# Perceiver block on one core: new turn orders for the two streams, and the second vector transpose of the triangular inverse written contiguously

## The chip, the cores and the metric

The kernel runs on one NeuronCore of a Trainium2 chip. The metric is the device time of one execution, in microseconds (us). Before the change, three runs took 708.41, 710.17 and 711.63 us, so the median is 710.17 us. The execution that the profiler recorded is the one of 711.63 us; its span in the trace is 709.8 us.

## The reference, cut to what matters

A batch of 64 sequences of 32 tokens with 128 features goes through three residual blocks. All arithmetic is float32.

```python
x = x + L0_xattn(layernorm(x), ctx_1024, ...)   # causal self attention, attention over 257 context rows, MLP of 512
x = x + L0_attn(layernorm(x), ...)              # L=2 layers: delta-rule attention (H=8, DK=16, T=64 steps), gated MLP of 352
x = x + L0_ffn(layernorm(x), ...)               # 32 experts of width 64, top 8 of 32 by group, and one shared expert pair

# delta-rule attention, per batch and head, over the time steps
def step(S, inps):
    qi, ki, vi, bi = inps
    pred = einsum('bhkv,bhk->bhv', S, ki)
    S = S + bi[..., None, None] * ki[..., :, None] * (vi - pred)[..., None, :]
    return (S, einsum('bhkv,bhk->bhv', S, qi))
```

The kernel computes the recurrence without a loop over time. It builds the Gram matrices of the keys, cuts 64 steps into four chunks of 16, inverts each unit triangular 16x16 system, and applies the inverses with matmuls.

## The kernel before, in words

The tokens fill 16 column tiles of 128x128. They are split into two streams, A (`pr` = 0) and B (`pr` = 1), and each stream has two groups of four tiles (`u` = 0 and 1, `g = pr * 2 + u`). Stream A owns four PSUM banks, stream B the other four.

The order of all work is written out by hand in two strings. `XTURNS` (line 81) orders the cross-attention phase: each letter takes the next stage of the list `CROSS` for that stream. `TURNS` (lines 87 to 89) does the same for the rest. `XSTEPS` and `STEPS` are the resulting lists, and every engine (TensorE, ScalarE, GpSimd, VectorE, and SyncE for some stages) walks through the same list and issues its own part of each stage. So each engine executes in the order of the list, and waits on semaphores for the parts of other engines. An instruction that waits holds back everything that stands behind it on its engine.

Stages of the cross phase: `st0`, `nm0` (layernorm), `sas`, `sap`, `sar` (self attention: scores, probabilities, residual and statistics), `nm1`, `c0` to `c9` (attention over the context; score of tile n, transpose of tile n-1, output of tile n-2), `cr0`, `cr1` (residual after each half), `nm2`, `up0`, `up1`, `dn` (MLP), `nm3`. SyncE loads the context in two halves of eight ring slots; the second half (stream B) goes into the slots that A has released. After `nm3`, the residual goes through DRAM (`x_mid`, lines 413 and 417) and comes home turned.

Stages of the rest, for each of two layers: `n1`, `tr`, `pj0`, `pj1` (projections, line 606), `sq`, `rs`, `kq` (head norms), `kt0`, `gram0` to `gram3` (lines 565 and 1275), `ext` (chunks gathered, line 1282), `inv0` to `inv3` (inverse of both groups, on VectorE), `lout` (ScalarE spreads the inverses out, line 863), `ah0`, `ah1` (inverses applied, line 579), `wt`, `s1`, `p1` to `s3`, `p3` (lines 647, 657), `o` (line 668), `onorm` (VectorE), `otr`, `wo`, `n2`, `mtr`, `gu0` to `gu2` (gated MLP, lines 694 and 697), `down` (line 703). Then `fin`, and routing: `eln`, `etr`, `elog`, `ro0`, `ro1`, `ro2`, `ec`. The expert phase has 34 steps for each stream, `x0` and `x1` with index -1 (the shared expert) to 15; each is a gate matmul (line 731), an up matmul (736) and the down matmul of the expert before (741), 128x512 each.

The inverse works lane by lane. `inv0` transposes 32x32 blocks so that rows of a system lie in partitions' free dimension (line 1292), and at the end of `inv3` the transpose of line 1304 brings the result into `back`, 128x1024 float32. Its output is written as `"p (n r) -> p r n"`, with a step of 16 elements (64 bytes) from one element to the next. `lout` then reads `back` with `r` innermost: contiguous.

Copies of ScalarE are recorded on line 759 (a helper), transposes of TensorE on line 469, or on 612 and 615.

Of the kernel before, what the change touches and what calls it, by code (L numbers as in the profile page):

```python
# [27 lines left out]
NB = GT * H  # L28
C16, NC = 16, T // 16
# [23 lines left out]
class Steps:  # L53
# [19 lines left out]
    def end(self):  # L73
# [4 lines left out]

CROSS = ["st0", "nm0", "sas", "sap", "sar", "nm1", "c0", "c1", "c2", "c3", "c4", "c5", "cr0", "c6", "c7", "c8", "c9", "cr1",
         "nm2", "up0", "up1", "dn", "nm3"]  # L80
XTURNS = "BBAABAABABAAAAAAABAAAABABABABBBAABBBBBBABABBBB"
PREP = ["n1", "tr", "pj0", "pj1", "sq", "rs", "kq", "kt0"]
SOLVE = ["gram0", "gram1", "gram2", "gram3", "ext", "lin", "inv0", "inv1", "inv2", "inv3", "lout", "ah0", "ah1", "wt",
         "s1", "p1", "s2", "p2", "s3", "p3", "o", "onorm"]
OUT = ["otr", "wo", "n2", "mtr", "gu0", "gu1", "gu2", "down"]
ROUTE = ["eln", "etr", "elog", "ro0", "ro1", "ro2", "ec"]
TURNS = ("AAABBAABAABBABAAABABAAABBAABABABBBABABAAAAAAAABBABABAAABBABAABAABBABABAAABAABAABAABAABAABBABABABB"
         "BABBBBBAAABAAAABBABABBBBAABAABAABAAAABABABBBBABABBBBAAABABABABABBABBAAABAABAABABABBAAAAABAAAABAAA"
         "BABABBBBABBBBBBBBABABABBAABBBBBABABBBBBABBBBBABBABBB")


def cross_schedule():

    streams = [iter(CROSS), iter(CROSS)]
    return [(next(streams["AB".index(turn)]), "AB".index(turn)) for turn in XTURNS]

# [4 lines left out]
def schedule():  # L101
# [7 lines left out]
    streams = [iter(stages), iter(stages)]  # L109
    return [(*next(streams["AB".index(turn)]), "AB".index(turn)) for turn in TURNS]  # L110

# [4 lines left out]
def perceiver(nc, x, ctx_t, ctx_z, ctx_last, rows, cols, w1, w2, wqkvb, wo, wgu, wd, gate_t, gate_bias,  # L116
              we_gate, we_up, we_down, sh_gate, sh_up, sh_down, ident_in, causal_in, spread_in, before_in, out):
    with ExitStack() as stack:
# [3 lines left out]
        def sem(name):  # L122
            return stack.enter_context(nc.semaphore(name))
# [69 lines left out]
        r = [yr[g][:, GT:2 * GT, :] for g in range(NG)]  # L193
# [49 lines left out]
        XL = [take((NU * NB * C16,)) for pr in range(2)]  # L243
# [5 lines left out]
        back = [work[pr * NU + 1] for pr in range(2)]  # L249
# [62 lines left out]
        l_inv = sem("l_inv")  # L312
# [50 lines left out]
        def nth(kind, p):  # L363

            return int(kind[1]) * (NPAIR + 1) + p + 1
# [391 lines left out]
        def _(act):  # L757
# [6 lines left out]
            for kind, pr in XSTEPS:  # L764
                bank = 4 * pr
                if kind[0] == "c" and kind[1] != "r" and int(kind[1:]) < NT:
                    n = int(kind[1:])
# [51 lines left out]
            for kind, l, pr in STEPS:  # L819
                pi = l * 2 + pr  # L820
                for u in range(NU):
# [36 lines left out]
                             GA[g].rearrange("p (n c) -> p n c", c=T)[:, :, 0:C16], chunk[0]).then_inc(s_ext0[u], 1)  # L858
                    elif kind == "lout":
                        act.wait_ge(l_inv, pi + 1)  # L860
                        lanes = back[pr].rearrange("p (n r) -> p n r", r=C16)[:, u * NB:(u + 1) * NB, :]
                        for j in range(NC):
                            last = copy(TT[g].rearrange("p (n c) -> p n c", c=T)[:, :, j * C16:(j + 1) * C16], lanes, chunk[j])
                        last.then_inc(l_out[u], 1)
# [25 lines left out]
                    elif kind[:2] == "gu":  # L890
                        c = int(kind[2])
# [19 lines left out]
                    elif kind in ("x0", "x1") and u == int(kind[1]):  # L911
                        p, n = l, nth(kind, l)
# [98 lines left out]
        def _(dve):  # L1011
# [84 lines left out]
            for kind, pr in XSTEPS:  # L1096
                bank = 4 * pr
                if kind[0] == "c" and kind[1] != "r":
                    n = int(kind[1:])
# [5 lines left out]
                if kind in ("cr0", "cr1"):  # L1105
                    u = int(kind[2])
# [6 lines left out]
                    for jj in range(GT):  # L1113
                        n = u * GT + jj
# [6 lines left out]
                    for jj in range(GT):  # L1121
                        n = u * GT + jj
# [83 lines left out]
            for kind, l, pr in STEPS:  # L1206
# [20 lines left out]
                for u in range(NU):  # L1227
# [58 lines left out]
                    elif kind[:3] == "inv" and u == 0:  # L1286
# [13 lines left out]
                        if part == len(PIVOTS) - 1:  # L1300
                            for j in range(NC):
                                last = dve.memset(XL[pr][:, j * C16:j * C16 + (C16 - 1) * (T + 1) + 1:T + 1], 1.0)
                            st.after(last)
                            dve.transpose(back[pr].rearrange("p (n r) -> p r n", r=C16),
                                          XL[pr].rearrange("p (r c) -> p r c", r=C16)).then_inc(l_inv, 1)
                    elif kind in ("s1", "s2", "s3"):
                        dve.wait_ge(s_s[u], pi * 3 + int(kind[1]))
                        states = psum[:, bank * 512:(bank + 2) * 512].rearrange("p (b n) -> p b n", b=2)[:, :, 0:GT * HQ]
# [3 lines left out]
                    elif kind in ("p1", "p2", "p3"):  # L1312
                        c = int(kind[1])
# [16 lines left out]
                    elif kind[:2] == "gu":  # L1330
                        c = int(kind[2])
# [17 lines left out]
                    elif kind in ("x0", "x1") and u == int(kind[1]):  # L1349
                        p, n = l, nth(kind, l)  # L1350
# [99 lines left out]
```

## Time and profile before

| | |
|---|---|
| median of three runs | 710.17 us (708.41 to 711.63) |
| profiled execution | 711.63 us, span 709.8 us |
| TensorE matmul busy | 574.2 us, 81% of the span |
| VectorE busy | 446.3 us, 63% |
| ScalarE busy | 255.2 us, 36% |
| GpSimd busy | 106.6 us, 15% |
| mean granted TensorE clock | 0.855 of full |

Busy time is the time in which an engine's instructions execute. In the rows of slices each digit is the busy share of one fortieth of the span (17.7 us) in tenths, 9 for 90% or more; PEclk is the granted TensorE clock in tenths.

### The profile page before, as it was taken

The page shows a single profiled execution, that of the slowest core. Times are in us where ns is not written, and L with a number is a line of the kernel's source. Part 1 is how long each engine was busy: PE and PEld are TensorE (multiplying, and loading weights), DVE is VectorE, ACT ScalarE, POOL GpSimd, SP SyncE. Part 2 cuts the span into 40 slices and gives each one's busy share as a digit, 9 for nine tenths or more (in the row PEclk, how much of TensorE's full clock was granted, in tenths as well). Part 3 has the DMA queues.
Part 4 walks back from the last instruction along what each step waited for, and adds up shares of the span by engine and source line. Part 5 has one row for each costly group of instructions (what it writes and reads, how often), then busy time and mean ns, then how long its engine had stood idle before and what let it go on. Part 6 is the DMA issues. An engine that isn't in the chain of part 4 may idle for free.

```text
span 709.8 us, 15631 instructions
## 1 busy us (share of the span) xinstructions
PE 574.2 (81%) x6608; PEld 379.0 (53%) x6608; DVE 446.3 (63%) x1103; ACT 255.2 (36%) x571; POOL 106.6 (15%) x148
## 2 busy tenths in 40 slices
PE   1576992578679899895688969888996889999995
PEld 0433472357569876673467945784463434444442
DVE  3853388697995535678637675676447765555553
ACT  1265650274241442553373224434322322222221
POOL 2255463440000011202120010201011000000000
PEclk9967997675555789997999558998999999999999
DMA  8998002100000000000000050002121325442232
GB/s 334 312 301 306 2 1 60 60 1 1 3 2 4 3 1 3 3 2 0 1 2 4 3 188 2 3 4 67 30 62 57 89 77 128 117 116 75 82 81 44
DMA packets 19078, 46.68 MB, mean 66 GB/s; under 512 B 3809, under 2 KB 8545, under 8 KB 18753
## 3 DMA queue, kind: packets, MB, share of 16 engines
q1 hardware_dynamic: 18368, 45.43, 21.2%
q8 instruction: 52, 0.85, 0.5%
q10 hardware_dynamic: 640, 0.26, 0.2%
q14 instruction: 18, 0.14, 0.1%
HBM read 43.32 MB, written 2.36 MB: 64 GB/s over the span
## 4 chain that ended last, share of the span: by engine, by line
PE 57%; DVE 25%; ACT 7%; POOL 4%; SPq 2%; issue 2%; DMA 2%; DVEq 0%; POOLq 0%
PE psum L736 7%; PE psum L741 7%; PE psum L731 7%; PE psum L565 4%; PE psum L579 3%; PE psum L469 3%; PE psum L694 3%; PE psum L697 3%; ACT arena L759 3%; POOL rstd L939 2%; PE psum L657 2%; PE psum L606 2%; SPq L413 2%; PE psum L668 2%; PE psum L647 2%
## 5 line engine op out<-in xcount | busy, mean ns | idle before, releaser
L918 ACT ACTIVATE arena<-psum 128x512 f32<-128x512 f32 x68 | 40.6, 597 | 127.3 <-PE psum L731 113.7
L1359 DVE TENSOR_TENSOR arena<-psum,arena 128x512 f32<-128x512 f32 x64 | 44.2, 691 | 56.9 <-PE psum L736 56.1
L741 PE MATMUL psum<-arena,wed_sb 128*128 128x512 f32 x128 | 66.3, 600 | 0.0
L759 ACT ACTIVATE arena<-psum 128x512 f32<-128x512 f32 (+1 forms) x72 | 34.3, 501 | 66.1 <-PE psum L565 47.4
L565 PE MATMUL psum<-arena 32*64 32x128 f32 x1024 | 47.6, 358 | 10.5 <-DVE XA L1275 6.7
L1364 DVE TENSOR_TENSOR arena<-arena 128x512 f32<-128x512 f32 x64 | 44.3, 693 | 14.1 <-PE psum L741 12.8
L938 POOL TENSOR_TENSOR ve<-ss,eps_rms 128x4 f32<-128x4 f32 x16 | 4.6, 286 | 310.5 <-ACT yr L810 192.2
L565 PEld LDWEIGHTS psum<-arena 32*64 32x64 f32 x1024 | 42.0, 184 | 15.1 <-DVE XA L1275 8.1
L469 PE MATMUL psum<-ident,yn 128*128 128x128 f32 x72 | 16.3, 388 | 38.2 <-DVE yn L1024 21.4
L736 PE MATMUL psum<-yT,weu_sb 128*128 128x512 f32 x68 | 35.7, 607 | 7.0 <-DVE arena L1359 5.0
L741 PEld LDWEIGHTS psum<-arena,wed_sb 128*128 128x128 f32 x128 | 24.5, 192 | 31.2 <-issue 21.7
L939 POOL TENSOR_TENSOR rstd<-ve,neg_half 128x4 f32<-128x4 f32 x32 | 35.7, 1115 | 2.5
L731 PE MATMUL psum<-yT,weg_sb 128*128 128x512 f32 x68 | 35.1, 598 | 0.0
L731 PE MATMUL psum<-w_sb,weg_sb 128*128 128x512 f32 x68 | 34.7, 592 | 0.0
L736 PE MATMUL psum<-w_sb,weu_sb 128*128 128x512 f32 x68 | 34.7, 592 | 0.0
L469 PEld LDWEIGHTS psum<-ident,yn 128*128 128x128 f32 x72 | 12.0, 199 | 42.0 <-DVE yn L1024 22.0
L469 PE MATMUL psum<-ident,act_o 128*128 128x128 f32 x72 | 12.3, 307 | 19.0 <-DVE act_o L1030 13.4
L736 PEld LDWEIGHTS psum<-yT,weu_sb 128*128 128x128 f32 x68 | 12.6, 190 | 24.8 <-issue 14.5
L579 PE MATMUL psum<-wed_sb,arena 64*64 64x32 f32 x512 | 21.5, 255 | 5.0 <-ACT arena L759 5.0
L579 PEld LDWEIGHTS psum<-wed_sb,arena 64*64 64x64 f32 x512 | 21.3, 179 | 5.9 <-ACT arena L759 5.4
L759 ACT ACTIVATE yT<-psum,colv 128x512 f32<-128x512 f32 x12 | 8.0, 686 | 43.9 <-PE psum L469 43.9
L703 PEld LDWEIGHTS psum<-wd_sb,arena 128*128 128x128 f32 (+1 forms) x192 | 21.9, 191 | 3.3 <-DVE arena L1334 2.8
(284 smaller groups left out, 1200.7 us busy)
## 6 DMA issues: line engine op xcount, KB each, us to landing
arena<-shares SPq DMA_DIRECT2D x64, 256.0 KB, 4.0
arena<-in_ctx_t SPq DMA_DIRECT2D x16, 514.0 KB, 7.3
arena<-in_ctx_z SPq DMA_DIRECT2D x16, 512.0 KB, 8.5
XA<-in_x SPq DMA_DIRECT2D x1, 1024.0 KB, 4.9
zlast<-in_ctx_last SPq DMA_DIRECT2D x4, 256.0 KB, 16.0
X<-x_mid SPq DMA_DIRECT2D x2, 512.0 KB, 4.5
weg_sb<-in_we_gate SPq DMA_DIRECT2D x2, 512.0 KB, 6.1
weu_sb<-in_we_up SPq DMA_DIRECT2D x2, 512.0 KB, 7.1
```

What stands on the lines that cost most here:

```text
L469: last = pe.transpose(bank[:, jj * D:(jj + 1) * D], src[u][:, jj, :], ident[:, :])
L565: last = pe.matmul(banks[bank + hh][s2 * T:(s2 + 1) * T, m * D:(m + 1) * D].rearrange("p (c q) -> p c q", c=2), KT[g][par][rows_, c0:c0 + ...
L579: last = pe.matmul(two_parts(bank[rows_, :], t % 2, h), lhs[rows_, n * T:(n + 1) * T], two_parts(rhs[rows_, :], t, h), start=True, stop=True)
L703: last = pe.matmul(b0[:, jj * D:(jj + 1) * D], hm[g][0:fn, c, jj * D:(jj + 1) * D], wd_sb[0:fn, l, c, :], start=(c == 0), stop=(c == 2))
L731: pe.matmul(banks[4 * pr + 2 * (n % 2)], weg_sb[:, w, :], yT[g][:, :], start=True, stop=True).then_inc(x_gate[pr], 1)
L736: pe.matmul(x1, weu_sb[:, w, :], yT[g][:, :], start=True, stop=True).then_inc(x_up[pr], 1)
L741: pe.matmul(x3, wed_sb[:, (p - 1) % (NPAIR + 1), :], act_a[pr], start=(p == 0), stop=False, skip_group_check=True).then_inc(x_down[pr], 1)
L759: return act.activation(out_, in_, ACT.Copy, scale=scale)
L918: act.activation(act_g[pr], banks[4 * pr + 2 * (n % 2)], ACT.Silu).then_inc(x_silu[pr], 1)
L939: pool.tensor_tensor(rstd[u][:, 0:n], v, neg_half[:, 0:n], ALU.pow).then_inc(done, 1)
L1359: dve.tensor_tensor(act_gu[pr], banks[4 * pr + 1], act_g[pr], ALU.mult).then_inc(x_gu[pr], 1)
L1364: dve.tensor_tensor(act_a[pr], share[pr][k % 2][:, (p % PER) * GW:(p % PER + 1) * GW], act_gu[pr], ALU.mult).then_inc(x_a[pr], 1)
```

## The change

Two strings of turns are replaced, and the layout of `back` is turned from `(n r)` to `(r n)`. The transpose of line 1304 then writes contiguously, and the four copies of each `lout` read with a step of 64 elements (256 bytes) from one element to the next.

```diff
-XTURNS = "BBAABAABABAAAAAAABAAAABABABABBBAABBBBBBABABBBB"
+XTURNS = "AABAABABBABAAAAAABABABABAABABBAABBBABBBABABBBB"
...
-TURNS = ("AAABBAABAABBABAAABABAAABBAABABABBBABABAAAAAAAABBABABAAABBABAABAABBABABAAABAABAABAABAABAABBABABABB"
-         "BABBBBBAAABAAAABBABABBBBAABAABAABAAAABABABBBBABABBBBAAABABABABABBABBAAABAABAABABABBAAAAABAAAABAAA"
-         "BABABBBBABBBBBBBBABABABBAABBBBBABABBBBBABBBBBABBABBB")
+TURNS = ("AABAABAABABAABBAABABABAABBAABAABABBAABBAABAAAAAAABBABABAABBABABAABABABAABAABABABBBABABABABAABAABAB"
+         "ABBABAAABBAABAABABABABABABABABABABABABAAABBBBBBBBABAAABBABBABBBBBABABBBAABAAABAABABABBBABBAABBA"
+         "BBBABAABABBBAABABABAAABBBAABAABAABBBABABBBABBAABBBABAB")
...
-                        lanes = back[pr].rearrange("p (n r) -> p n r", r=C16)[:, u * NB:(u + 1) * NB, :]
+                        lanes = back[pr].rearrange("p (r n) -> p n r", r=C16)[:, u * NB:(u + 1) * NB, :]
...
-                            dve.transpose(back[pr].rearrange("p (n r) -> p r n", r=C16),
-                                          XL[pr].rearrange("p (r c) -> p r c", r=C16)).then_inc(l_inv, 1)
+                            dve.transpose(back[pr], XL[pr]).then_inc(l_inv, 1)
```

Written out, with a small a or b for the stream, the lists change as follows.

- Cross phase, before: bst0 bnm0 ast0 anm0 bsas asas asap bsap asar bsar anm1 ac0..ac5 bnm1 acr0 ac6 ac7 ac8 bc0 ac9 bc1 acr1 bc2 anm2 bc3 bc4 bc5 aup0 aup1 bcr0 bc6 bc7 bc8 bc9 bcr1 adn bnm2 anm3 bup0 bup1 bdn bnm3.
- Cross phase, after: ast0 anm0 bst0 asas asap bnm0 asar bsas bsap anm1 bsar ac0..ac5 bnm1 acr0 bc0 ac6 bc1 ac7 bc2 ac8 ac9 bc3 acr1 bc4 bc5 anm2 aup0 bcr0 bc6 bc7 aup1 bc8 bc9 bcr1, and the rest as before.
- First solve, before: alout binv0 aah0 binv1 aah1 awt (as1 to ap3) binv2 binv3 ao blout aonorm bah0 aotr awo. After: alout aah0 aah1 awt binv0 binv1 (as1 to ap3) ao binv2 binv3 aonorm blout aotr bah0 awo.
- Between the layers, before: bo ars akq bonorm akt agram0 botr agram1 agram2 bwo agram3 aext bn2 ainv0 bmtr bgu0 ainv1 bgu1 ainv2 bgu2 ainv3 bdown bn1 btr alout bpj0 bpj1 bsq brs bkq aah0 aah1. After: bo ars bonorm akq botr bwo bn2 akt bmtr agram0 bgu0 agram1 bgu1 agram2 bgu2 agram3 aext bdown ainv0 bn1 ainv1 btr ainv2 bpj0 bpj1 ainv3 bsq alout aah0 aah1 brs bkq.
- Late, before: stream A's routing (aro0 aro1 aro2) precedes bonorm, and A's first expert steps stand among botr, bwo, bgu0 to bgu2 and bdown. After: bo aeln bonorm aetr aelog aro0 botr bwo aro1 bn2 bmtr aro2 bgu0 bgu1 bgu2 bdown bfin aec beln ax0(-1) betr belog bro0 ax0(0) ax0(1) bro1 ax0(2) to ax0(4) bro2 ..., so no expert step of A stands before bdown.

## Rows read from the trace of the kernel before

**Rows 1.** The page: busy time of each engine; busy tenths of PE in 40 slices.
```profile
PE 574.2 (81%) x6608; PEld 379.0 (53%) x6608; DVE 446.3 (63%) x1103; ACT 255.2 (36%) x571; POOL 106.6 (15%) x148
PE   1576992578679899895688969888996889999995
```

**Rows 2.** Windows: length, busy PE, PEld, DVE, ACT, POOL, clock, DMA share, GB/s.
```profile
40.00:60.00 20.00, 16.64 (x216) 8.97 (x215) 8.68 (x25) 10.99 (x33) 11.09 (x12) 0.77 0.94 330
...
400.00:420.00 20.00, 17.00 (x240) 14.61 (x239) 16.32 (x37) 3.56 (x6) 0.00 (x0) 0.50 0.31 95
480.00:580.00 100.00, 86.63 (x276) 42.79 (x277) 62.32 (x152) 31.18 (x74) 8.77 (x12) 0.95 0.23 62
```

**Rows 3.** Timeline of DVE, opening: start, duration, line, tiles [idle before <-releaser].
```profile
21.94 0.29 DVE L1141 TENSOR_TENSOR wed_sb<-psum,causal 128x128 f32<-128x128 f32 x1 [1.82 <-PE psum L526]
...
38.74 0.42 DVE L1102 TENSOR_REDUCE nmax<-psum 128x1 f32<-128x257 f32 x1 [1.06 <-PE psum L486]
```

**Rows 4.** Timeline of PE, cross phase: transposes of nm2, then A's up.
```profile
67.14 1.11 PE L469 MATMUL psum<-ident,yn 128*128 128x128 f32 x4 [4.48 <-ACT yn L782]
...
75.74 7.51 PE L544 MATMUL psum<-yT,w_sb 128*128 128x512 f32 x16
```

**Rows 5.** Timeline of SP's queue: last large weight, then the residual leaves.
```profile
25.05 1.08 SPq L406 DMA_DIRECT2D wd_sb<-in_wd  x1
...
107.17 15.54 SPq L413 DMA_DIRECT2D x_mid<-XA  x24
```

**Rows 6.** DMA issues by line: size of one, median us to landing.
```profile
wd_sb<-in_wd SPq DMA_DIRECT2D x1, 384.0 KB, 18.9
```

**Rows 7.** Groups by line and shape: count, busy us, mean ns, idle before.
```profile
L1304 DVE STREAM_TRANSPOSE yr<-mid 128x1024 f32<-128x1024 f32 x2 | 3.8, 1922 | 0.1
...
L1089 DVE TENSOR_TENSOR s<-p1T,p 128x128 f32<-128x128 f32 x12 | 3.5, 292 | 0.4
...
L1341 DVE TENSOR_TENSOR yn<-yn,rowv 128x512 f32<-128x512 f32 x2 | 1.4, 692 | 0.1
...
L1147 DVE STREAM_TRANSPOSE p1T<-p 128x128 f32<-128x128 f32 x2 | 0.6, 308 | 0.0
```

**Rows 8.** Timeline of DVE, first inverse: first and last pivot, 56 elements each.
```profile
184.45 0.26 DVE L1297 TENSOR_TENSOR rowv<-mid 128x56 f32<-128x56 f32 x1
...
197.34 0.22 DVE L1297 TENSOR_TENSOR rowv<-mid 128x56 f32<-128x56 f32 x1
```

**Rows 9.** Timeline of ACT: the eight copies of the first `lout`.
```profile
200.02 5.02 ACT L759 ACTIVATE arena<-yr,small 128x512 f32<-128x512 f32 x8 [0.45 <-DVE yr L1304]
```

**Rows 10.** Timeline of PE: inverses applied, s1, the last of o, p1.
```profile
202.64 13.87 PE L579 MATMUL psum<-wed_sb,arena 64*64 64x32 f32 x256 [4.95 <-ACT arena L759]
...
363.59 7.66 PE L579 MATMUL psum<-wed_sb,arena 64*64 64x32 f32 x256
...
376.77 1.16 PE L647 MATMUL psum<-arena,pc 16*64 16x64 f32 x64
...
404.88 7.02 PE L668 MATMUL psum<-arena,weu_sb 64*64 64x32 f32 x128
...
458.65 1.77 PE L657 MATMUL psum<-arena,pcT 64*64 64x64 f32 x64 [2.71 <-DVE arena L1309]
...
473.67 3.90 PE L668 MATMUL psum<-arena,zlast 64*64 64x32 f32 x128
```

**Rows 11.** Timeline of PE, late: gates of A, B's down, B's first gate.
```profile
487.71 1.02 PE L731 MATMUL psum<-yT,weg_sb 128*128 128x512 f32 x2
...
519.28 5.52 PE L703 MATMUL psum<-wd_sb,arena 128*128 128x128 f32 x48
524.63 1.02 PE L731 MATMUL psum<-yT,weg_sb 128*128 128x512 f32 x2
...
527.21 1.02 PE L731 MATMUL psum<-yT,weg_sb 128*128 128x512 f32 x2
...
586.06 1.02 PE L731 MATMUL psum<-w_sb,weg_sb 128*128 128x512 f32 x2
```

More of the change, by code:

```diff
@@ L86 @@
 ROUTE = ["eln", "etr", "elog", "ro0", "ro1", "ro2", "ec"]
-TURNS = ("AAABBAABAABBABAAABABAAABBAABABABBBABABAAAAAAAABBABABAAABBABAABAABBABABAAABAABAABAABAABAABBABABABB"
-         "BABBBBBAAABAAAABBABABBBBAABAABAABAAAABABABBBBABABBBBAAABABABABABBABBAAABAABAABABABBAAAAABAAAABAAA"
-         "BABABBBBABBBBBBBBABABABBAABBBBBABABBBBBABBBBBABBABBB")
+TURNS = ("AABAABAABAABBAABABABAABBAABAABABBAABAABBAAAAAAABBABABAABBABABAABABABAABAABABABBBABABABABAABAABAB"
+         "ABBABAAABBAABAABABABABABABABABABABABABAAABBBBBBBBBABAAABBABBABBBBBABABBBAABAAABAABABABBBABBAABBA"
+         "BBBABAABABBBAABABABAAABBBAABAABAABBBABABBBABBAABBBABAB")
 def cross_schedule():
```

## The prediction, on record before the result was known

> **What bounds the kernel now.** The page first. TensorE is busy in 81% of the span, VectorE in 63%; from the 27th slice on TensorE's digits are 8s and 9s, and before that they are mixed [rows 1]. So the last third is bound by TensorE's own work: a transfer or a vector instruction saved there is worth nothing, and only idle time of TensorE counts. Everywhere else the two streams wait for each other in the order of the lists, and the reader is to see in the timelines which engine stood idle and who ended it. The windows show a second quantity, the granted clock. In 400 to 420 us TensorE is busy for 17 of 20 us with the clock at 0.50, the lower of its two levels (1.2 against 2.4 GHz) [rows 2]; the same 256 small matmuls of line 579 take 13.87 us at 202 us and 7.66 us at 363 us [rows 10]. Before the slow ones TensorE had been idle for 4.95 us behind a long row of equally small Gram matmuls; before the fast ones it had run the 128-row projections. A reordering can therefore cost or give several microseconds by the clock alone.
>
> The sum is made against the profiled execution, 711.63 us (span 709.8, 1.8 around it). The median of the three runs is 1.46 lower.
>
> **The opening.** VectorE is the long pole until the first context score. In the trace it waits twice: 1.82 us for the first self-attention scores, because statistics and norms of both streams stand ahead of them, and 1.06 us for the first context score [rows 3]. In the new list A's scores run on TensorE while VectorE does bst0 and bnm0, and bsar runs while A's nm1 does; both waits go, so the first context maximum comes 2.9 us earlier. The next gap is TensorE's 4.48 us before the nm2 transposes [rows 4], where only bc2 stood beside A's residual, statistics and norm. Now bc3, bc4 and bc5 stand there too. They need stream B's context, slots 0 to 5. The last weights were issued at 25.05 and land 18.9 us later, at 44 [rows 5, 6]; then six pairs of 1.05 MB at 330 GB/s [rows 2] take 19 us, so bc5 starts at 63 at the earliest. Behind it stand about 2 us of bc5, ScalarE's norm of nm2 (3.2), the transposes and the copy: A's up starts at about 71 in place of 75.74 [rows 4]. That is -4.8. Behind it the order is nearly the same, and the end of the phase, where SyncE's queue issues the residual at 107.17 [rows 5], moves with it. Ends: nothing if the data land later, and -7.4 (2.9 + 4.48) if they land earlier. I take -4.8.
>
> **The transpose.** Four instructions of 1024 elements at 1.92 us. An elementwise operation costs (692 - 292) / 384 = 1.04 ns an element and 0.16 us fixed; the contiguous transpose of 128 elements takes 0.308 us [rows 7]. At 1.04 ns the 1024 elements take 1.07 + 0.17 = 1.24 us, 0.68 less. That the step is what costs shows in the pivots: 56 elements picked 64 bytes apart take 0.26 us, the last pivot's 56 take 0.22 [rows 8], which is 0.7 ns an element, and 0.68 / 1024 is 0.66. If the rate is not of the layout, the saving is 0; if all is, 4 x 0.68 = 2.7. The Vector Engine (DVE) Microarchitecture Reference of the Trainium skill, section 3.8, says that the transpose is pipelined for one element per cycle and lane; by it all four would save that 0.68, and at 1.92 this trace shows no contiguous one of this size.
>
> Of the four, the first can give at most 0.45, since ScalarE stands idle only for that long before the copies [rows 9]; together with the earlier `asq` on ScalarE I put 0.5 there. The second and third lie on the chain: 0.9 and 0.7. The fourth is hidden behind stream A's MLP. Sum -2.1, ends 0 and -2.7.
>
> **The copies of lout.** 32 copies of 512 elements, eight in 5.02 us, so 0.63 each, now read 256 bytes apart. No row has ScalarE reading so. I take 0 (the nearest rows of that engine read runs). The other end is VectorE's 0.66 ns on each of 512 elements, 0.34 a copy: four copies stand before the first matmul of each `ah`, four times, so +5.4.
>
> **First solve.** aonorm now precedes blout on ScalarE and aotr precedes bah0 on TensorE. TensorE then waits for onorm on VectorE (about 2.8 us) where it had waited about as long for the copies of blout: 0.
>
> **Between the layers.** bonorm goes ahead of akq on VectorE: A's Gram matmuls start some 10 us later, B's MLP 10 us earlier, and the two interleave. Counting the instructions of both through, A's `lout` on ScalarE, now behind bsq, lets aah0 begin at 365.6 in place of 363.59 [rows 10]: +2. If TensorE's idle time before it drops the clock, the 7.66 become 13.87: +6.2 more, the upper end. In return bkq no longer precedes A's s1: TensorE finished `ah` at 371.2 and `wt` needs 1.2, yet s1 began at 376.77 [rows 10]. 3.1 of that goes. And B's p1 had waited 2.71 for VectorE, which did A's eln first [rows 10]; now eln comes after `o`. So B's `o`, over at 477.6 [rows 10], is over 5.8 - 2 earlier. A's own `o` in layer 1 ran at the low clock, 7.02 for 128 matmuls against B's 3.90 [rows 10]: between 0 and -6.2, since more large matmuls precede it now; half, -3. B's end of `o` relative to before: -6.8 (477.6 to 470.8).
>
> **Late.** From B's `o` to the end of B's down before: 477.6 to 524.63, 47 us, filled with seven expert steps of A (gates from 487.71, a step is 527.21 - 524.63 = 2.58 us) [rows 11]. After: without them, but with A's three routing parts on VectorE, I count 36 (1.3 copies and squares, 4.8 norm, 3.3 ro0, wo, 5.5 ro1, n2, mtr: 18.4; then 17.6 for gu and down). B's down thus ends at 470.8 + 36 = 506.8. But now no expert step has been done. Before, the span ended 123.7 after B's first gate at 586.06 [rows 11], which had 44 of 68 steps before it. After, B's routing takes about 43.6 us behind its down: final norm, statistics, norm, transposes, logits and sigmoid 14.5, ro0 3.3, a step held up behind it 3.7, ro1 5.5, by when 3.5 steps of A are done; then 5.5 steps (14.2), 1.5 of idle time at ro2 and 0.9 for ec. With nine steps of A done by then, 59 x 2.58 = 152.2 remain, and the same tail, 123.7 - 44 x 2.58 = 10.2: end = 506.8 + 43.6 + 152.2 + 10.2 = 712.8, against 709.8: +3.0 net of everything since 363.
>
> **Sum.** -4.8 (opening) - 2.1 (transpose) + 3.0 (solve and late) = -3.9: 707.7, in terms of the median 706.3. The +3.0 has ends: -7 if all clocks turn out well and TensorE's 13.4 idle microseconds in 480 to 580 [rows 2] shrink by a third, and +12 if the small matmuls of B's solve, `ah` and `o`, fall to the low clock (3.85 and 7.8 more).
>
> **Rivals.**
> - Slower, 718. The expert steps were what kept TensorE busy and its clock up in B's tail. Place: from A's aah0 to B's down. Without them `bah` and B's `o` run at 0.50 as A's did (+11.7 over the forecast). It decides once B's down ends after about 510. For it: the 0.50 window, [rows 2]; against: B's `o` ran fast before, with no expert step ahead of it. Chance 0.23.
> - No change from the order, 709: what the opening gives is paid back late (+3 more) and only the transpose is left. For it: saturation at the end; against: the opening's waits are plain. Chance 0.14.
> - The copies pay for the stride, 711.5 (706.3 + 5.4). For it: VectorE's pivots; against: nothing seen on ScalarE. Chance 0.10. SBUF, State Buffer, in the Trainium skill (Specifications) states that at least two accesses to a 16-byte line are needed for full bandwidth, which would charge these reads; the 0.66 ns of VectorE agrees.
> - The transpose is not cheaper, 708.4: inside the forecast's own range.
> - Much faster, 698: the data of B's context land early (-2.6) and the late part gives another 6. Chance 0.06.
>
> **Numbers.** Forecast 706, chance 0.47, its own range 701 to 711. Range for 8 in 10: 696 to 717, which leaves out the worst of the clock case. A change under 0.5% (3.6 us) can't be told from none. Faster than 706.6: 0.40 of the forecast's 0.47 plus 0.06, 0.46. Within: 0.07 of the forecast, 0.14, and 0.08 of the stride case, 0.29. Slower: the rest, 0.25.
>
> **What would show it.** The DMA issue of line 413 at about 102 in place of 107.17; line 1304 at 1.24 us; copies of `lout` at 0.63 each; aah0 8 us (not 14) long and starting 5 earlier than 365.6; B's down over at about 502; idle time of TensorE between A's first gate and the third part of B's routing. Wrong would be: SyncE's issue unmoved, copies of 0.95, line 579 and 668 of layer 1 at the low clock, or a B tail (o to down) longer than 40 us.

## The result and the profile after

The kernel after takes 730.49 us (median of four runs, 728.17 to 731.55) against 709.98 us for the kernel before on the same chip (708.41 to 711.63): 1.028 times as long, interval 1.025 to 1.032. Forecast were 706.3 us and a range of 696 to 717. The profiled execution after has a span of 725.2 us, 15.4 longer than before. One program's executions differ in their mean granted TensorE clock and, with it, by up to 20 us, so the medians below are over all executions, while the ratios leave the slowest out on both sides and are not given where only one is left.

The page of the kernel after (busy time by engine, PE's busy tenths and its clock in 40 slices of 18.1 us):

```profile
PE 582.2 (80%) x6608; PEld 387.7 (53%) x6608; DVE 446.4 (62%) x1103; ACT 269.7 (37%) x571; POOL 105.2 (15%) x148
PE   2787970877598899787589768996688999999994
...
PEclk9888995775557599889657977898979999999998
```

Against [rows 1], ScalarE is busy for 14.5 us more, TensorE for 8.0 more with the same 6608 matmuls, VectorE for as long as before to 0.1. The first is the copies. The second goes with the clock: its mean is 0.834 in this profile and was 0.855 in the one before.

The groups by line and shape, kernel after (count, busy us, mean ns, idle before), and behind them the copies of the kernel before. They answer [rows 7] and [rows 9]:

```profile
L1304 DVE STREAM_TRANSPOSE yr<-mid 128x1024 f32<-128x1024 f32 x2 | 2.5, 1245 | 0.1
...
L759 ACT ACTIVATE arena<-yr,small 128x512 f32<-128x512 f32 x16 | 17.3, 1178 | 0.0
L759 ACT ACTIVATE arena<-pcT,small 128x512 f32<-128x512 f32 x16 | 17.2, 1157 | 0.4 <-DVE pcT L1304 0.4
```

```profile
L759 ACT ACTIVATE arena<-yr,small 128x512 f32<-128x512 f32 x16 | 10.0, 708 | 0.5 <-DVE yr L1304 0.5
L759 ACT ACTIVATE arena<-pcT,small 128x512 f32<-128x512 f32 x16 | 10.0, 707 | 19.1 <-DVE pcT L1304 19.1
```

The transpose fell from 1922 to 1245 ns, 0.68 us four times. Each of the 32 copies (eight in each of the four `lout`, four for each group) rose from 708 to 1157 or 1178 ns: 0.46 us more, or 0.9 ns for each of its 512 elements, 14.5 us in all on ScalarE.

SyncE's queue, one wait of TensorE in the cross phase, and ScalarE's first eight copies, kernel after; they answer [rows 5] (107.17) and [rows 9] (5.02 us for eight). The first line is the issue of the first load of B's context:

```profile
37.61 0.33 SPq L398 DMA_DIRECT2D arena<-in_ctx_t  x1
...
60.12 0.64 PE L486 MATMUL psum<-arena,wed_sb 128*32 128x257 f32 x8 [0.94 <-DMA arena<-in_ctx_z]
...
66.85 5.63 PE L544 MATMUL psum<-yT,w_sb 128*128 128x512 f32 x8
...
100.02 5.14 SPq L413 DMA_DIRECT2D x_mid<-XA  x8
191.50 8.69 ACT L759 ACTIVATE arena<-yr,small 128x512 f32<-128x512 f32 x8
```

In the kernel before, that first load was issued at 43.26:

```profile
43.26 0.33 SPq L398 DMA_DIRECT2D arena<-in_ctx_t  x1
```

TensorE's timeline after: line 579 is `ah`, 668 `o`, 703 `down`, 731 an expert's gate. It answers [rows 10] and [rows 11]:

```profile
195.91 3.62 PE L579 MATMUL psum<-wed_sb,arena 64*64 64x32 f32 x64 [6.20 <-ACT arena L759]
200.23 10.45 PE L579 MATMUL psum<-wed_sb,arena 64*64 64x32 f32 x192 [0.69 <-ACT arena L759]
...
364.88 3.62 PE L579 MATMUL psum<-wed_sb,arena 64*64 64x32 f32 x64 [7.10 <-ACT arena L759]
369.18 10.45 PE L579 MATMUL psum<-wed_sb,arena 64*64 64x32 f32 x192 [0.68 <-ACT arena L759]
402.19 3.92 PE L668 MATMUL psum<-arena,weg_sb 64*64 64x32 f32 x128
...
437.51 2.06 PE L579 MATMUL psum<-mid,arena 64*64 64x32 f32 x64 [0.97 <-ACT arena L759]
441.74 3.62 PE L579 MATMUL psum<-mid,arena 64*64 64x32 f32 x64 [2.17 <-ACT arena L759]
...
476.49 3.90 PE L668 MATMUL psum<-arena,zlast 64*64 64x32 f32 x128
...
510.48 5.52 PE L703 MATMUL psum<-wd_sb,arena 128*128 128x128 f32 x48
519.05 1.12 PE L731 MATMUL psum<-yT,weg_sb 128*128 128x512 f32 x2 [2.17 <-ACT yr L759]
...
560.83 1.02 PE L731 MATMUL psum<-w_sb,weg_sb 128*128 128x512 f32 x2
```

The reader is to see three things. `ah` of line 579 is broken in pieces, with waits for line 759 in front of every piece shown: TensorE eats the inverses faster than ScalarE now spreads them out. A's `ah` of layer 1 ran in one piece of 7.66 us at 363.59 [rows 10]; now it is over at 379.6, 8.4 later, and all of it is at the lower clock. B's `down` is over at 516.0, earlier than the 524.8 of [rows 11], and the end is still 15.4 later, since no expert step stands before it.

Three of the windows before, for the kernel after; they answer [rows 2]:

```profile
40.00:60.00 20.00, 15.76 (x232) 8.62 (x224) 11.70 (x37) 11.32 (x34) 6.62 (x8) 0.83 1.02 391
400.00:420.00 20.00, 15.59 (x350) 13.94 (x349) 17.30 (x36) 6.25 (x10) 0.00 (x0) 0.91 0.41 128
480.00:580.00 100.00, 80.85 (x285) 44.62 (x282) 62.63 (x181) 33.03 (x77) 8.14 (x12) 0.88 0.23 56
```

The low stretch of 400 to 420 is gone (0.91 against 0.50): A's `o` runs at 3.9 us a half in place of 7.0. In 480 to 580 TensorE is idle for 19.2 us in place of 13.4, at a clock of 0.88 in place of 0.95. In 40 to 60 the DMA moved 391 GB/s in place of 330: the loads of B's context start 5.65 us earlier, so more of them lie in this window.

### The profile page after: what moved, and what is told of

Its sections match the earlier page's. It is cut to its first block, busy times and chain, and to the rows that moved or that the text cites. A ratio compares the mean times of both kernels' runs of the same rounds, so it can differ in the third digit from the quotient of the medians.

```text
span 725.2 us, 15630 instructions
## 1 busy us (share of the span) xinstructions
PE 582.2 (80%) x6608; PEld 387.7 (53%) x6608; DVE 446.4 (62%) x1103; ACT 269.7 (37%) x571; POOL 105.2 (15%) x148
## 4 chain that ended last, share of the span: by engine, by line
PE 60%; DVE 21%; ACT 9%; POOL 3%; SPq 2%; issue 2%; DMA 1%; DVEq 0%; POOLq 0%
PE psum L736 8%; PE psum L731 8%; PE psum L741 7%; PE psum L579 5%; ACT arena L759 4%; PE psum L606 4%; PE psum L668 3%; PE psum L694 3%; PE psum L565 3%; PE psum L697 3%; PE psum L703 2%; PE psum L657 2%; PE psum L647 2%; POOL rstd L939 2%; SPq L413 2%
## 5 line engine op out<-in xcount | busy, mean ns | idle before, releaser
L565 PE MATMUL psum<-arena 32*64 32x128 f32 x1024 | 44.1, 331 | 11.5 <-DVE XA L1275 6.8
L1363 DVE TENSOR_TENSOR arena<-arena 128x512 f32<-128x512 f32 x64 | 44.3, 692 | 13.6 <-PE psum L741 13.6
L565 PEld LDWEIGHTS psum<-arena 32*64 32x64 f32 x1024 | 38.0, 167 | 17.9 <-DVE XA L1275 7.8
L579 PE MATMUL psum<-wed_sb,arena 64*64 64x32 f32 x512 | 28.2, 291 | 14.7 <-ACT arena L759 14.7
L469 PE MATMUL psum<-ident,act_o 128*128 128x128 f32 x72 | 15.1, 368 | 29.8 <-DVE act_o L1030 17.7
L579 PEld LDWEIGHTS psum<-wed_sb,arena 64*64 64x64 f32 x512 | 27.6, 222 | 16.0 <-ACT arena L759 16.0
L939 POOL TENSOR_TENSOR rstd<-ve,neg_half 128x4 f32<-128x4 f32 x32 | 34.1, 1067 | 2.5
L1308 DVE TENSOR_TENSOR arena<-psum,small 128x512 f32<-128x512 f32 x24 | 16.0, 688 | 26.6 <-PE psum L647 26.5
L469 PEld LDWEIGHTS psum<-ident,act_o 128*128 128x128 f32 x72 | 11.6, 190 | 33.8 <-DVE act_o L1030 18.5
```

The lines of the kernel that those rows point to most:

```text
L469: last = pe.transpose(bank[:, jj * D:(jj + 1) * D], src[u][:, jj, :], ident[:, :])
L565: last = pe.matmul(banks[bank + hh][s2 * T:(s2 + 1) * T, m * D:(m + 1) * D].rearrange("p (c q) -> p c q", c=2), KT[g][par][rows_, c0:c0 + ...
L579: last = pe.matmul(two_parts(bank[rows_, :], t % 2, h), lhs[rows_, n * T:(n + 1) * T], two_parts(rhs[rows_, :], t, h), start=True, stop=True)
L939: pool.tensor_tensor(rstd[u][:, 0:n], v, neg_half[:, 0:n], ALU.pow).then_inc(done, 1)
L1363: dve.tensor_tensor(act_a[pr], share[pr][k % 2][:, (p % PER) * GW:(p % PER + 1) * GW], act_gu[pr], ALU.mult).then_inc(x_a[pr], 1)
```

## The experiments

"Old" and "new" lists are those of before and after. Ratios are against the kernel before on the same chip and in the same session, where its medians were 706.5 to 708.2 us. The first two lines of the new `TURNS`, as the section on the change prints them, have slips (98 and 95 letters). The kernel ran with 96 letters in each:

```python
TURNS = ("AABAABAABAABBAABABABAABBAABAABABBAABAABBAAAAAAABBABABAABBABABAABABABAABAABABABBBABABABABAABAABAB"
         "ABBABAAABBAABAABABABABABABABABABABABABAAABBBBBBBBBABAAABBABBABBBBBABABBBAABAAABAABABABBBABBAABBA"
         "BBBABAABABBBAABABABAAABBBAABAABAABBBABABBBABBAABBBABAB")
```

**One part alone.** Layout alone, both orders alone, `XTURNS` alone.

```diff
# e_layout: lists old
+ lanes = back[pr].rearrange("p (r n) -> p n r", r=C16)[:, u * NB:(u + 1) * NB, :]
+ dve.transpose(back[pr], XL[pr]).then_inc(l_inv, 1)
# e_order: layout old
+ XTURNS = new; TURNS = new
# e_cross: layout and TURNS old
+ XTURNS = new
```

> The kernel before with the new layout alone: line 1304 writes contiguously, lout reads 256 bytes apart; both strings of turns as before. The changed kernel shows 1.245 us for the transpose (0.67 less) and 8.7 us for the eight copies of lout (5.0 before). Theory S (the stride is a small part): each of the four inverses loses half of 3.7 us ahead of the first ah, less 0.67, where ScalarE is on the path: +1.2 for the first and second, less for the others, so +3 to +5 us, about 714. Rival theory L (the layout is the main cause, through the clock as well): +12 us or more, over 721. Third possibility (copies hidden): within 0.5% of before.

> Both new orders, old layout of back. Theory O (the order between first solve and expert phase costs most): 719 to 723 us, since the layout gives back only 4 to 8 of the 20 lost. Rival L (layout is the main cause, the order is neutral or better): 703 to 708. With e_cross at 703 the difference is the price of TURNS alone.

> The kernel before with the new order of the cross phase alone. In the changed kernel the issue of line 413 starts at 100.02 instead of 107.17 us. If that gain lives to the end, 703 us (-7.15). Rival: part is given back because the clock of the later small matmuls, or the data of the residual, take another course: 706 or more.

| | median us | ratio, interval | profiled span, clock |
|---|---|---|---|
| e_layout | 734.29 | 1.033, 1.024 to 1.042 | 732.3, 0.815 |
| e_order | 722.38 | 1.015, 1.006 to 1.025 | 720.9, 0.835 |
| e_cross | 704.51 | 0.996, 0.993 to 1.000 | 711.6, 0.834 |

The layout by itself is slower, by as much as the whole change: the intervals of the two ratios overlap. Both orders together are slower too, by about 1.5%, and `XTURNS` alone is not, so the new `TURNS` costs something, though it was not run without the new `XTURNS`. The timeline of TensorE with the layout alone:

```profile
199.79 3.62 PE L579 MATMUL psum<-wed_sb,arena 64*64 64x32 f32 x64 [6.21 <-ACT arena L759]
204.07 10.45 PE L579 MATMUL psum<-wed_sb,arena 64*64 64x32 f32 x192 [0.66 <-ACT arena L759]
...
406.97 7.04 PE L668 MATMUL psum<-arena,weg_sb 64*64 64x32 f32 x128
413.82 7.02 PE L668 MATMUL psum<-arena,weu_sb 64*64 64x32 f32 x128
...
455.12 2.06 PE L579 MATMUL psum<-mid,arena 64*64 64x32 f32 x64
459.08 10.45 PE L579 MATMUL psum<-mid,arena 64*64 64x32 f32 x192 [1.90 <-ACT arena L759]
```

B's `ah` of layer 1, one piece of 7.66 us at 445.77 in the kernel before, waits in the middle for a copy, and behind that wait the other 192 records run at the lower clock: 4.0 + 10.45 us. (The program issues 128 small matmuls for one `ah`, and the trace has 256 records of them, two for each.) The old lists hid the old copies; they do not hide these.

With both orders and the old layout:

```profile
359.26 13.87 PE L579 MATMUL psum<-wed_sb,arena 64*64 64x32 f32 x256 [5.30 <-ACT arena L759]
395.76 3.92 PE L668 MATMUL psum<-arena,weg_sb 64*64 64x32 f32 x128
...
459.92 7.04 PE L668 MATMUL psum<-arena,XA 64*64 64x32 f32 x128
466.77 7.02 PE L668 MATMUL psum<-arena,zlast 64*64 64x32 f32 x128
```

**Does ScalarE pay for the step, or for reading?** `back` stays contiguous for the transpose, each copy reads runs and writes with the step of 256 bytes.

```diff
- lanes = back[pr].rearrange("p (n r) -> p n r", r=C16)[:, u * NB:(u + 1) * NB, :]
- last = copy(TT[g].rearrange("p (n c) -> p n c", c=T)[:, :, j * C16:(j + 1) * C16], lanes, chunk[j])
+ lanes = back[pr].rearrange("p (r n) -> p r n", r=C16)[:, :, u * NB:(u + 1) * NB]
+ last = copy(TT[g].rearrange("p (n c) -> p c n", c=T)[:, j * C16:(j + 1) * C16, :], lanes, chunk[j])
```

> The kernel before with back contiguous (transpose at 1.245 us), but lout reads it in runs of 32 contiguous elements and writes its output 256 bytes apart. If ScalarE pays for the address step in any direction, its copies are 1.1 to 1.2 us each and the time is that of e_layout. If only reads pay, the copies stay at 0.63 to 0.71 and the time is 708 us, 2 less than before.

It took 722.06 us, ratio 1.011 (1.004 to 1.019). The copies in its groups:

```profile
L759 ACT ACTIVATE arena<-pcT,small 128x512 f32<-128x512 f32 x16 | 15.5, 1136 | 18.5 <-DVE pcT L1304 18.5
L759 ACT ACTIVATE arena<-yr,small 128x512 f32<-128x512 f32 x16 | 15.4, 1134 | 0.0
```

1135 ns against 707: the step costs ScalarE about the same whether it reads or writes with it. The time of the kernel was expected to be that of e_layout and is 12 us less (5 by the fit below); the reason stays open.

**Which part of TURNS.** Both lists have done the same steps at 57 (B's `wt` of layer 0), 77 (A's `akq` and B's `onorm`, layer 1 ahead) and 137 (A's `fin`, B's `ah0` of layer 1), so they can be joined there. All five with `XTURNS` new and the old layout.

```diff
# e_late
+ TURNS = old[:137] + new[137:]
# e_early
+ TURNS = new[:137] + old[137:]
# e_first
+ TURNS = new[:77] + old[77:]
# e_s1
+ TURNS = new[:57] + old[57:]
# e_mid
+ TURNS = old[:57] + new[57:137] + old[137:]
```

> The complement: the new XTURNS, the old layout, the old TURNS up to step 137 and the new ones behind it. Theory 1 (late part): 716 to 722, B's down ends about 510, B's first expert gate about 45 us behind it, no expert step of A before that down. Theory 2 (between the solves): 703 to 707, and aah0 of layer 1 at 7.66 us as in the kernel before.

> The kernel before with the new XTURNS, the old layout, and the new TURNS only up to step 137 (where both lists have done the same steps of A and B: up to A's down, final norm and B's ah0 in layer 1), the old list behind it. Reference: the new XTURNS alone 704.5, both new lists with the old layout 722.4. Theory 1, the loss of the list lies in its late part (B's tail without expert steps, as the kernel after shows 35.6 + 44.8 us in which no expert step of A is done): this one is 700 to 706, B's o ends at 474 or earlier and the expert steps of A stand beside B's tail again. Theory 2, the loss lies between the solves, in the low clock of A's aah0 (13.87 us in place of 7.66) and what follows: 714 to 722, with line 579 of layer 1 at 13.87 and B's o at 7.0 a half.

> The new XTURNS, the old layout, the new TURNS up to step 77 alone (first solve, and B's onorm ahead of A's akq), the old list behind it. Both theories: 703 to 707, the first solve was forecast to change nothing. If bonorm ahead of akq is what costs, A's Gram matmuls of layer 1 start up to 10 us later and it is 710 to 714.

> The new XTURNS, the old layout, the new TURNS up to step 57 only (A's aonorm, aotr ahead of B's lout and ah0 in the first solve), the old list behind. At a mean clock of 0.855 the executions so far come to a span of 702.4 with the new XTURNS alone and 710.3 with the new list up to step 77. Theory 1, the first solve is what costs: about 709 at that clock, B's aah0 (A's ah0 of layer 1) starts 7 us later than the 356.1 of the old list. Theory 2, bonorm ahead of akq is what costs: 703, A's ah0 of layer 1 at 357 to 359, if the clock rises in the first solve as it does in the kernel before.

> The new XTURNS, the old layout, the new TURNS from step 57 to 137 alone (B's onorm, otr, MLP interleaved with A's Gram matmuls, B's k_q behind A's ah), the old list before and behind. Theory, the interleave between the layers delays A's ah0 by some 10 us and gives the same back in A's solve, and nothing more: A's ah0 of layer 1 at 359 to 361, B's o over at 473 to 476, span 702 to 706 at a clock of 0.855. Rival, it is a gain of its own: below 700.

| | median us | ratio, interval | profiled span, clock |
|---|---|---|---|
| e_late | 719.06 | 1.010, 1.001 to 1.020 | 715.4, 0.831 |
| e_early | 716.10 | 1.009, 1.004 to 1.014 | 715.9, 0.838 |
| e_first | 727.90 | not given | 726.3, 0.821 |
| e_s1 | 715.36 | 1.012, 1.005 to 1.019 | 714.2, 0.834 |
| e_mid | 714.01 | 1.008, 1.002 to 1.013 | 716.2, 0.837 |

Neither theory of the first pair held alone: against `XTURNS` alone, at equal clock by the fit below, the late half costs about 4 us and the early half about 7, but both together (e_order) only 8, so they do not simply add. TensorE's timeline, first with the old list up to 137 (e_late), then with the new one (e_early):

```profile
356.10 7.66 PE L579 MATMUL psum<-wed_sb,arena 64*64 64x32 f32 x256
396.02 7.04 PE L668 MATMUL psum<-arena,weg_sb 64*64 64x32 f32 x128
...
438.42 5.52 PE L703 MATMUL psum<-wd_sb,arena 128*128 128x128 f32 x48
...
466.48 3.90 PE L668 MATMUL psum<-arena,zlast 64*64 64x32 f32 x128
```

```profile
366.24 13.87 PE L579 MATMUL psum<-wed_sb,arena 64*64 64x32 f32 x256 [5.31 <-ACT arena L759]
402.75 3.92 PE L668 MATMUL psum<-arena,weg_sb 64*64 64x32 f32 x128
...
445.07 5.52 PE L703 MATMUL psum<-wd_sb,arena 128*128 128x128 f32 x48
...
477.71 3.90 PE L668 MATMUL psum<-arena,zlast 64*64 64x32 f32 x128
```

Up to the end of A's `ah` the new list is 16.3 us behind (380.1 against 363.8): 10.1 of a later start and 6.2 of clock. Not all of the 10.1 is the order. At the end of B's `o` of layer 0 e_early is 6.4 behind already (299.1 against 292.7), where A's `o` of layer 0 had run at 7.04 us a half in place of 3.92:

```profile
221.56 7.04 PE L668 MATMUL psum<-arena,weg_sb 64*64 64x32 f32 x128
```

In e_order, which has the same list as e_early up to 137, that `o` ran at 3.92 and A's `ah` of layer 1 began at 359.26. Against e_late (356.10) the order thus delays the start by about 3, less against two of the three profiles of `XTURNS` alone (357.82 and 358.44), and 6.2 more is `ah` itself at the lower clock. A's solve gives this back: in e_early A's `o` begins 36.5 us after the start of `ah`, not 39.9, and ends 7.7 after that, not 13.9, so that it is over at 410.4 against 409.9. In e_order it is over at 403.6. Behind it B's `lin` and first `inv` stand after A's `o`, and B's `lout` and `ah0` ahead of A's `down`. There A's `down` is 6.6 later in e_early than in e_late and B's `o` 11.2, but in e_order A's `down` begins when that of e_late does (438.29, 438.42) and B's `o` is over 3.4 later. So these milestones depend on the execution's clock as much as on the list.

e_first was expected at 703 to 714 and took 727.9. It has B's `onorm` ahead of A's `kq` but not the interleave behind it, and A's `ah` of layer 1 began at 372.31, against 358.59 in e_s1. Of these 13.7 us, 8.1 stand already at the end of B's `o` of layer 0 (299.9 against 291.7), where A's `o` ran at the lower clock (below); 5.6 come behind. With the interleave they do not come: from the end of that `o` to A's `ah` it is 72.5 us in e_first, 67.1 in e_early and 66.9 in e_s1.

**Can the clock be held up?** First: 12 matmuls of 512 columns in the wait ahead of A's `ah` in layer 1, in e_order. Second: one such matmul behind each eight small ones (16 records) in the first half of A's `ah` in layer 0, in e_cross. Nothing reads them.

```diff
# e_fill, in kind "a", for half 0, u 0, layer 1, stream A
+ pe.wait_ge(g_diag[u], pi * 4 + 4)
+ dense(b0, 12)
  pe.wait_ge(l_out[u], pi + 1)
# e_mix, in blocks(), for half 0, layer 0, stream A
+ if spare is not None and n % 4 == 3:
+     dense(spare, 1)
```

> Both new lists, the old layout, and 12 matmuls of 512 columns (nothing reads them) on TensorE in the 5.3 us in which it waits for ScalarE's copies of lout ahead of A's ah0 in layer 1. Reference without them 722.4, line 579 there 13.87 us in one row. Theory clock, the small matmuls are slow because of what TensorE did before: line 579 takes 7.7 to 10, A's o stays at 3.9 a half, and the end comes 3 to 6 us earlier, 716 to 719. Rival, the low clock comes from the small matmuls themselves, whatever stood before: line 579 stays at 13.87 and the time is 722 to 724.

> The new XTURNS alone, and in the first half of A's ah of layer 0 a matmul of 512 columns (nothing reads it) behind each eight of the small ones, eight in all. Without them those 256 small matmuls take 13.87 us at 0.50 in every profile so far. If small matmuls alone keep the clock down: the second half of ah runs at 27 ns a matmul, 3.5 to 4 us in place of 6.9, A's o at 3.9 a half, and the time falls 2 to 5 us, 700 to 702. If the clock stays at 0.50 whatever is mixed in: the eight cost 0.45 each, +3.6, about 708.

e_fill took 716.77 us (ratio 1.013, 1.007 to 1.019), e_mix 716.44 (1.000, 0.992 to 1.008, from two of its ten executions; the other eight took 715 to 723 us at mean clocks of 0.825 to 0.844). Their timelines, in this order:

```profile
360.85 2.75 PE L586 MATMUL psum<-spread 96*128 96x512 bf16 x12
366.32 13.01 PE L579 MATMUL psum<-wed_sb,arena 64*64 64x32 f32 x256 [2.71 <-ACT arena L762]
```

```profile
195.10 0.61 PE L588 MATMUL psum<-spread 96*128 96x512 bf16 x1
195.64 1.07 PE L579 MATMUL psum<-wed_sb,arena 64*64 64x32 f32 x16
...
206.42 7.04 PE L579 MATMUL psum<-wed_sb,arena 64*64 64x32 f32 x128
```

The twelve ran at the upper clock (0.23 us each), TensorE then still waited 2.71 us, and `ah` ran at the lower one. The eight did not bring it up either: the second half still took 7.04 us. So neither of these two additions helped. That no large matmuls beside `ah` could is not shown: e_fill left a pause of 2.71 us ahead of it. e_order without the twelve had a median of 722.38, but in another session and with executions from 716 to 731, and by the fit below the two are alike (710.6 and 711.2), so no gain of them is shown. The eight cost 3.4 by that fit (706.2 against 702.8), as eight at the lower clock would.

**Is it the program or the execution?** Two of the kernels were profiled once more, and the one that seemed to gain was timed and profiled again.

> The kernel with the new list up to step 57 once more, as a single look, to see whether two executions of one program get the higher clock at the same instruction. If what TensorE does decides it alone: the granted clock of every stretch of 20 us is the same in both to 0.02 and the spans agree to 0.3%. If not: the same instructions behind the same ones run at 0.50 in one and at 1.00 in the other, most likely in A's o of layer 0 (7.04 against 3.92 us a half).

> The kernel with the new list up to step 77 a second time, one look. The first profile (span 726.3, clock 0.821) had A's o of layer 0 at 7.04 a half. If the clock is a matter of the execution: an execution near 715 has that o, or A's o of layer 1, at 3.92, and the instructions before it are the same. If the clock follows from the program alone: 726 again, with 7.04 at both.

> The kernel with the new XTURNS alone a second time. Its executions so far ran at mean clocks of 0.831 to 0.858 and took 702.4 to 717.7. If it is a gain: the median is 0.3 to 0.7% below that of the kernel before, and at a mean clock of 0.855 the span is 702 to 703 against 706.7. If the first result was chance: within 0.2%. Where its profile comes out at another clock than the first one (0.834), the stretches in which the two differ hold the same instructions at 7.04 and 3.92 us or 13.87 and 7.66 us, and the difference of the spans is the sum of these to 2 us.

> The kernel with the new XTURNS alone a third time, one look, for a second pair of profiles of one program. If the clock is a matter of the execution, the spans of the three profiles spread over 702 to 712 and each difference lies in where the clock rises in A's solves; if not, all three agree to 0.3%.

e_first_again is the program of e_s1: span 713.6 against 714.2, `o` of layer 0 at 3.92 and `o` of layer 1 at 7.04 in both. e_first_b is that of e_first: 726.4 against 726.3, and `o` of layer 0 at 7.04 in both. So in these two pairs the clock was the same each time the program ran. The window of A's first solve (195 to 236 us; columns as in [rows 2]), e_first, then e_s1:

```profile
195.00:236.00 41.00, 40.86 (x898) 39.42 (x900) 26.45 (x53) 7.51 (x17) 0.00 (x0) 0.50 0.01 3
```

```profile
195.00:236.00 41.00, 36.47 (x900) 34.07 (x898) 29.41 (x65) 12.49 (x26) 0.00 (x0) 0.67 0.01 3
```

Up to step 57, beyond that window, the two lists are the same. In one, TensorE had next to no pause and got the upper clock only behind the window; in the other the clock rose inside it. What decides that was not found. Five kernels share the list up to there, the old layout and the new `XTURNS`: A's `o` of layer 0 ran at 3.92 a half in e_s1 and e_order, and at 7.04 in e_first, e_early and e_fill. e_fill differs from e_order only by the twelve matmuls, which come 125 us behind that `o`. And other executions of the same two programs were timed at other clocks (e_first once at 0.846, 715.73 us). Neither reading is excluded: a program may have a pattern that it mostly repeats, and now and then another.

e_cross_b: 709.73 us against 708.15, ratio 1.001 (0.997 to 1.006); e_cross_c 714.42. The first ratio of 0.996 is not confirmed: the time with `XTURNS` alone is no different from before within what was measured, though it brings SyncE's issue of line 413 to 99.2, 101.3 and 100.7. In all three profiles A's `o` of layer 1 is at 7.0 a half and ends at 411.5, 417.1 and 412.0, against 411.9 before: the opening's gain is gone by there, in executions whose mean clock was 0.834, 0.829 and 0.830 (0.855 in the profile before). No version that beats the kernel before was found.

**Clock and work apart.** Over 148 executions of before, after and eleven of these kernels (two of before's, at 761 and 1813 us, left out), a straight line fits the span by the mean granted clock, with one slope and an own level for each program (`XTURNS` alone has two levels, one for each session): 4.6 us for each 0.01 of clock, 1.6 us left over. The level of a program with four or five executions is good to about 1.6 us. This is a fit, not a cause shown: what lowers the clock also adds waits. The levels at a clock of 0.855 are: before 706.7, XTURNS alone 702.4 and 703.1, e_s1 703.6, e_late 707.1, e_mid 707.5, e_early 709.4, both orders 710.6, e_fill 711.2, e_mix 706.2, e_first 710.6, strided writes of ScalarE 710.7, layout 715.4, after 718.4. By it, of the 21 us between before and after, about 12 are work and waits (layout +9, `XTURNS` -4, `TURNS` +8, which add up to 13) and 9 are a mean clock of 0.835 in place of 0.855. By it, too, `XTURNS` alone is 4 us better at equal clock, and its executions lost that by running at a lower clock, 0.844 in the mean against 0.854.

## Why the prediction was wrong, step by step

- **The opening: right in kind, too small.** -4.8 was forecast and -7.15 measured (SyncE's issue at 100.02; with the same `XTURNS` in other profiles it was at 99.2 to 101.3, so -5.9 to -8.0). The term that was too small is the wait for B's context. The forecast let its loads begin behind the last weights at 44, so that `bc5` could not start before 63. They were issued from 37.61 on, when A's slots came free, and TensorE began that score at 60.12, still after a wait of 0.94 for the context. A's up began at 66.85 and not at 71. The forecast's other end, -7.4 if the data land earlier, is what came true.
- **The transpose: right in its size.** It took 1245 ns, 0.68 less, as worked out from [rows 7]. The Vector Engine (DVE) Microarchitecture Reference of the Trainium skill, section 3.8, gives one element per cycle and lane. The trace agrees for contiguous output, 1245 ns for 1024 elements; with the step of 64 bytes it was 1922. How much of the -2.1 reached the end can't be told apart from the copies.
- **The copies of `lout`: the first step that failed.** They were costed at 0, since "the nearest rows of that engine read runs", and the stride case got a chance of 0.10. They cost 0.46 us each (group means; the eight of [rows 9] were 0.63 each by the elapsed time and are 1.09 now). Even the other end, 0.34 a copy and +5.4, was too small: 16 copies stand ahead of a first matmul of `ah`, and 16 x 0.46 is 7.4. (That end added to the forecast gives 711.7, not the 711.5 of the rivals.) The rows that showed the thing itself were VectorE's pivots [rows 8], on another engine; the value taken came from rows that did not show it. SBUF — State Buffer, of the Trainium skill (Specifications), asks for two accesses to a 16-byte line for full bandwidth. The trace agrees: reads 256 bytes apart took 0.9 ns an element more.

  The other 16 copies were assumed hidden; the waits of 0.69, 0.68 and 2.17 us inside `ah` show that they are not. B's `o` is over at 480.4 in the kernel after, 6.6 later than in e_order (473.8), although its own `o` ran 6.2 faster. That makes 12.8, where the forecast had -2.1 for transpose and copies. From e_order to after the milestones move so: end of A's first `ah` +2.2, end of B's first `o` +3.3, start of A's `ah` in layer 1 +5.6, end of A's `o` +6.2, end of A's `down` +12.7 (456.5 against 443.8). So half of it came between A's `o` and A's `down`, where B's `ah` stands among A's MLP. There ScalarE is taken by eight copies from 433.10 to 441.68:

```profile
433.10 8.58 ACT L759 ACTIVATE arena<-pcT,small 128x512 f32<-128x512 f32 x8 [0.41 <-DVE pcT L1304]
```

  In that stretch (409.8 to 456.5, in e_order 403.6 to 443.8) TensorE is idle for 13.6 us in place of 9.2, and busy for 33.1 in place of 31.1 at a clock of 0.78 in place of 0.83.
- **First solve: nearly right.** 0 was forecast. e_s1 against `XTURNS` alone is +1 by the fit, which is within its error, and A's `ah` of layer 1 began at 358.59 and 359.74 (e_first_again) against 357.82, 363.57 and 358.44 (e_cross, e_cross_b, e_cross_c).
- **Between the layers: the second step that failed.** `aah0` was to begin at 365.6 less what opening and transpose give, 358.7; it began at 364.88, and in e_order, where only the opening gives, at 359.26 (forecast 360.8). So its place was right with the old layout, and 6.2 too early with the new one. Wrong was its length. The row [rows 10] of 13.87 us behind an idle time, against 7.66 without, was read, priced at +6.2 and put at the far end. In every profile of this case it went by that row. Twelve have no idle time directly ahead of this `ah`, and it takes 7.66 us: before, e_layout, e_wstride, e_mix, e_late, three of XTURNS alone, two of e_s1, two of e_first. Five, all with the new list from 57 to 137 (e_mid, e_early, e_order, e_fill, after), wait 2.7 to 7.1 us, and it takes 13 to 14.1.
- **A's solve: right in kind.** Forecast were -3.1 between A's `ah` and its `o`, -2.7 between those of B, and -3 (ends 0 and -6.2) for A's `o`. Measured from the end of `ah` to the start of `o` are 22.6 in place of 26.8 for A and 12.3 in place of 16.5 for B, -4.2 each, and A's `o` ran at 3.92 and 3.90, so -6.2, the good end.
- **B's `o` at -6.8: failed.** With opening and transpose it was to be over at 463.9; it is over at 480.4. With the old layout it was at 473.8, 7.8 over its share of the forecast (466.0), and 6.2 of that is `o` at 7.04 and 7.02. That is one of the two parts of the rival with chance 0.23. The other, B's `ah` at the lower clock, did not come (3.92 a half in e_order). In the kernel after B's `o` ran at 3.92 and 3.90, so that rival is not why it is slower.
- **Late: right.** `o` to `down` took 35.6 us (forecast 36), `down` to B's first gate 44.8 (43.6), that gate to the end 164.4 (162.4). In e_late these are 35.7, 44.9 and 164.4, in e_order 37.6, 45.1 and 164.4. (Two slips in the working change no sum: before B's first gate the old list has 24 of the 68 steps, and 44 behind it; and of TensorE's digits from the 27th slice on, the 31st is a 6 and the last a 5.) The +9.8 that this costs against the old list was to be covered by the -6.8 ahead of it; it was not covered.

So the sum of -3.9 became +15.4 in the profiled executions, a miss of 19.3: 16.5 at the end of B's `o` and 2.8 in the late part (244.8 against 242.0). Of the 16.5, by the milestones of e_order, the copies and what they trigger are 14.9 (12.8 against -2.1), and the orders 1.6 (7.8, less the 6.2 of B's `o`, which ran fast in the kernel after); the opening's better result is in these. What part of the 14.9 is waiting and what part is clock that followed from it was measured apart only for the stretch above.

## What to carry to other kernels

Look at who takes over a strided access, and how often. Here one side or the other had to have it, and moving it from 4 instructions of VectorE to 32 of ScalarE saved 2.7 us and cost 14.5. Where no row shows an engine doing a thing, take the price of the engine that does show it, not zero, and give that case the larger chance. And where a profile shows the same instructions at two durations, find what stands before each; if the change gives them the predecessor of the slow one, the slow duration is the forecast, and not the end of the range.

## What was not expected of the hardware

- ScalarE takes 0.9 ns more an element (1157 to 1178 against 708 ns for 512) when it reads float32 with a step of 256 bytes, and 0.8 (1135) when it writes so. VectorE's transpose of 1024 elements takes 0.66 ns an element less without its 64-byte step.
- TensorE was at the lower clock through 41 us without a pause (40.86 of 41.00 busy, clock 0.50, in one profile of e_first, 40.66 in the other, where the upper clock came only behind the stretch). In two experiments large matmuls mixed into `ah` or put in front of it did not raise it (the second half of `ah` still took 7.04 us, all of it 13.01). Kernels with the same instructions up to there had their first `o` at 3.92 a half in some profiles and at 7.04 in others (e_order, e_early).
- One program's executions range over 0.826 to 0.870 in mean clock and 700 to 720 us in span (before, leaving out the two outliers); a gain of 0.4% with an interval that ended at 1.000 went away in a second timing.
